# Two gate products handed from VectorE to ScalarE and GpSimd, and the last w_down tile's rounding kept on VectorE, in a quantised cross-attention and FFN kernel

### Which function is being tuned?

```python
# 8 cores; x [2,512,1024], ctx [2,1024,1024], Wg and Wu [2752,1024], Wd [1024,2752], float32
x = x + fake_quant(layernorm(x)) @ fake_quant(ctx)
y = rmsnorm(layernorm(x)) * rmsnorm_weight
q, s = quant_rows(y)                        # s = max|row| / 127, q = clip(round(y / s))
Wgq, wsg = quant_rows(Wg); Wuq, wsu = quant_rows(Wu)
gate = (q @ Wgq.T) * s * wsg.T
up   = (q @ Wuq.T) * s * wsu.T
h = silu(gate) * up
q2, s2 = quant_rows(h)
Wdq, wsd = quant_rows(Wd)
out = x + (q2 @ Wdq.T) * s2 * wsd.T
```

### What was edited?

- The gate products of chunks 4 and 5 (PSUM times row scales) are no longer made by VectorE: ScalarE copies the PSUM tile to `g_buf`, and GpSimd multiplies there.
- For the last two w_down tiles the parts' maxima are written into the words behind the staged tile, and the last part's maximum is taken over that part, the pad and those words at once; the separate reduction over the parts is gone. For that the pads are set later (they wait for one more word range to be free).
- All three parts of the last tile are rounded by VectorE; before, the middle one was GpSimd's.
- The second output group (tiles 4 and 5) is scaled by a ScalarE copy and finished by two GpSimd operations, as the first group was; the first group is stored first.
- The orders of all four engines are changed: the maxima of h over chunks 0 and 1 come after the first w_down tile, gate products come earlier among the weight tiles, tiles 6 and 7 have their maxima taken apart, w_d row scales are read later, and projections and transposes are interleaved in another way.

```diff
@@ -53,6 +53,7 @@
     CTX_CHUNK = 3
     W_BEFORE_Q = 4
     LAST = KD - 1
+    GATES_DVE = 4
     DP = I + PAD
     assert D == 2 * BANK and SK == D and KD == KS and D % PAIR == 0 and I % 2 == 0
 
...
@@ -132,6 +132,10 @@
         d_stage = [w_words[:, j * DP:j * DP + I] for j in range(KD)]
         d_padded = [w_words[:, j * DP:j * DP + I + 1] for j in range(KD)]
         d_pad = [w_words[:, j * DP + I:j * DP + I + 1] for j in range(KD)]
+        def d_part(j, n):
+
+            return w_words[:, j * DP + I + 1 + n:j * DP + I + 2 + n]
+
         early = wdT[:, :, :].rearrange("p i d -> p (i d)").bitcast(F32)
         late = CTX_CHUNK * KD * BANK
         late_slots = w_words[:, late:late + KS // 2 * SLOT].rearrange("p (s w) -> p s w", s=KS // 2)
...
@@ -310,7 +314,7 @@
                     for n in range(4):
                         cols = slice(n * I // 4, (n + 1) * I // 4)
                         sp.dma_start(d_stage[j][:, cols], src[:, cols]).then_inc(d_last_in[n], 16)
-            for n, s, value in ((1, y_made, 1), (0, y0_made, 1), (2, y_made, 2)):
+            for n, s, value in ((0, y0_made, 1), (1, y0_made, 2), (2, y_made, 1)):
                 j0, j1 = d_groups[n]
                 sp.wait_ge(s, value)
                 sp.dma_start(out_d[:, j0 * P:j1 * P], y_buf[:, j0 * P:j1 * P]).then_inc(out_stored, 16)
...
@@ -337,7 +340,7 @@
                     .then_inc(c_made, 1)
 
             def set_d_pad(j):
-                pool.wait_ge(up_mm, last_chunk_in(j * DP + I + 1) + 1)
+                pool.wait_ge(up_mm, last_chunk_in((j + 1) * DP) + 1)
                 pool.memset(d_pad[j], SCALE_MIN * Q_MAX7).then_inc(d_padded_set, 1)
 
             def round_w(i):
@@ -352,6 +355,14 @@
                     pool.tensor_scalar(w_int[0:rows(i), i % WQ, n * D:(n + 1) * D], w_floats(i)[:, n * D:(n + 1) * D],
                                        w_inv[0:rows(i), i, n:n + 1], Q_MAX7, ALU.mult, ALU.mult).then_inc(w_rounded, 1)
 
+            def weigh_gate(c):
+                cols = chunk_cols(c)
+                pool.wait_ge(gate_copied, c - GATES_DVE + 1)
+                pool.wait_ge(gate_lin, c)
+                pool.wait_ge(row_read, row_no["w", c, 0] + 1)
+                pool.tensor_tensor(g_buf[:, c % 2, 0:cols], g_buf[:, c % 2, 0:cols], w_rows[:, c % 2, 0, 0:cols], ALU.mult)\
+                    .then_inc(gate_lin, 1)
+
             def weigh_silu(c):
                 cols = chunk_cols(c)
                 pool.wait_ge(gate_act, c + 1)
@@ -381,24 +392,18 @@
                 pool.wait_ge(centred, 1)
                 pool.tensor_tensor(yw[:, :], yw[:, :], rms_b, ALU.mult).then_inc(yw_made, 1)
 
-            def round_last(g):
-                pool.wait_ge(d_coef, KD)
-                pool.wait_ge(tp_filled, turn_no["d", LAST - 2, len(parts) - 1] + 1)
-                pool.tensor_scalar(d_int[:, LAST % 2, last_cols(g)], d_stage[LAST][:, last_cols(g)], d_inv[:, LAST:KD], Q_MAX7,
-                                   ALU.mult, ALU.mult).then_inc(d_last_rounded[g], 1)
-
-            def finish_first():
-                cols = slice(d_groups[0][0] * P, d_groups[0][1] * P)
-                pool.wait_ge(y0_copied, 1)
+            def finish_y(n):
+                cols = slice(d_groups[n][0] * P, d_groups[n][1] * P)
+                pool.wait_ge(y0_copied, n + 1)
                 pool.wait_ge(row_read, row_no["d", 1] + 1)
                 pool.tensor_tensor(y_buf[:, cols], y_buf[:, cols], d_rows[:, cols], ALU.mult).then_inc(y0_scaled, 1)
-                pool.wait_ge(y0_scaled, 1)
+                pool.wait_ge(y0_scaled, n + 1)
                 pool.tensor_tensor(y_buf[:, cols], y_buf[:, cols], x_t[:, cols], ALU.add).then_inc(y0_made, 1)
 
             finish_ctx(0)
             finish_ctx(1)
+            round_w(0)
             finish_ctx(2)
-            round_w(0)
             finish_ctx(3)
             finish_ctx(4)
             finish_ctx(5)
@@ -407,8 +412,8 @@
             round_w(1)
             add_col()
             round_w(2)
+            weigh_norm()
             round_w(3)
-            weigh_norm()
             round_w(4)
             round_w(5)
             round_w(6)
@@ -420,33 +425,37 @@
             weigh_silu(0)
             round_w(12)
             round_w(13)
+            weigh_silu(1)
             round_w(14)
-            weigh_silu(1)
             round_w(15)
             round_w(16)
             round_w(17)
             round_w(18)
             weigh_silu(2)
+            round_w(19)
             set_d_pad(0)
             set_d_pad(1)
             set_d_pad(2)
             set_d_pad(3)
-            round_w(19)
             round_w(20)
             round_w(21)
             weigh_silu(3)
             round_d(0, 0)
+            weigh_gate(4)
+            round_d(0, 1)
+            weigh_gate(5)
             weigh_silu(4)
+            set_d_pad(4)
             weigh_silu(5)
-            round_d(0, 1)
             round_d(1, 0)
             round_h(0)
             round_d(1, 1)
-            set_d_pad(4)
             round_d(2, 0)
             round_d(2, 1)
+            round_d(3, 0)
             set_d_pad(5)
-            round_d(3, 0)
+            set_d_pad(6)
+            set_d_pad(7)
             round_d(3, 1)
             round_d(4, 0)
             round_d(4, 1)
@@ -454,8 +463,8 @@
             round_d(5, 1)
             round_d(6, 0)
             round_d(6, 1)
-            round_last(1)
-            finish_first()
+            finish_y(0)
+            finish_y(1)
 
         @block.scalar
         def _(act):
@@ -503,6 +512,12 @@
                     act.wait_ge(silu_made, c - 1)
                 read_rows(("w", c, 1), w_rows[:, c % 2, 1, 0:chunk_cols(c)])
 
+            def copy_gate(c):
+                cols = chunk_cols(c)
+                act.wait_ge(gate_mm, c + 1)
+                act.wait_ge(h_made, c - 1)
+                nc.scalar.activation(g_buf[:, c % 2, 0:cols], gate_up[c][:, 0, 0:cols], ACT.Copy).then_inc(gate_copied, 1)
+
             def silu(c):
                 cols = chunk_cols(c)
                 act.wait_ge(gate_lin, c + 1)
@@ -522,9 +537,9 @@
                 j0, j1 = row_groups[n]
                 read_rows(("d", n), d_rows[:, j0 * P:j1 * P])
 
-            def copy_first():
-                cols = slice(d_groups[0][0] * P, d_groups[0][1] * P)
-                act.wait_ge(down_mm, d_groups[0][1])
+            def copy_y(n):
+                cols = slice(d_groups[n][0] * P, d_groups[n][1] * P)
+                act.wait_ge(down_mm, d_groups[n][1])
                 nc.scalar.activation(y_buf[:, cols], y_flat[:, cols], ACT.Copy, scale=s2[:, 0:1]).then_inc(y0_copied, 1)
 
             def empty_last(g):
...
             silu(3)
-            read_up_rows(4)
             empty_w(20)
             empty_w(21)
+            read_up_rows(5)
+            copy_gate(4)
+            copy_gate(5)
             silu(4)
-            read_gate_rows(5)
-            read_up_rows(5)
             silu(5)
             empty_d(0, 0)
+            round_h(1)
             empty_d(0, 1)
-            round_h(1)
             empty_q2(0)
             empty_q2(1)
             empty_d(1, 0)
             empty_d(1, 1)
             empty_d(2, 0)
             empty_d(2, 1)
+            read_d_rows(0)
             empty_d(3, 0)
-            read_d_rows(0)
             empty_d(3, 1)
             empty_d(4, 0)
-            read_d_rows(1)
             empty_d(4, 1)
             empty_d(5, 0)
-            copy_first()
+            copy_y(0)
+            read_d_rows(1)
             empty_d(5, 1)
             empty_d(6, 0)
             empty_d(6, 1)
-            read_d_rows(2)
+            copy_y(1)
             empty_last(1)
             empty_last(2)
+            read_d_rows(2)
 
         @block.vector
         def _(dve):
@@ -779,14 +797,17 @@
                                         apply_absolute_value=True).then_inc(d_clamped, 1)
 
             def d_max_parts(j, landed, maxed):
+
+                dve.wait_ge(d_padded_set, j + 1)
                 for n, s in enumerate(landed):
-                    cols = slice(n * I // len(landed), (n + 1) * I // len(landed))
+                    first, end = n * I // len(landed), (n + 1) * I // len(landed)
                     dve.wait_ge(s, 16)
-                    nc.vector.tensor_reduce(d_part[:, j, n:n + 1], d_stage[j][:, cols], AX_X, ALU.max,
-                                            apply_absolute_value=True).then_inc(maxed, 1)
-                dve.wait_ge(maxed, len(landed))
-                dve.wait_ge(parts_set, 1)
-                nc.vector.tensor_reduce(d_amax[:, j:j + 1], d_part[:, j, :], AX_X, ALU.max).then_inc(d_clamped, 1)
+                    if n < len(landed) - 1:
+                        nc.vector.tensor_reduce(d_part(j, n), d_stage[j][:, first:end], AX_X, ALU.max,
+                                                apply_absolute_value=True).then_inc(maxed, 1)
+                dve.wait_ge(maxed, len(landed) - 1)
```

(138 more changed lines are left out.)

### What did one profiled run look like?

How to read it: one execution, slowest core, us unless ns; L and a number is a source line. 1 busy time by engine, 2 the same in 40 slices (tenths; PEclk the granted TensorE clock), 3 DMA queues, 4 the chain that set the end, 5 groups by cost and what they waited for, 6 DMA issues and landing times.

```text
span 135.2 us, 2267 instructions; the slowest of 8 cores (132.8 to 135.2 us)
## 1 busy us (share of the span) xinstructions
PE 82.9 (61%) x645; PEld 53.8 (40%) x651; DVE 102.5 (76%) x119; ACT 95.5 (71%) x88; POOL 94.2 (70%) x99
## 2 busy tenths in 40 slices
PE   0501197739453088459945975966990299876780
PEld 0401033204332074333624543534460289765670
DVE  0162701626899999998799799899899999999891
ACT  4303977197689482999899779487555789999940
POOL 4000379479999609999699957989636998887770
PEclk9999999965555557977997797797798556999998
DMA  3899999999999999999999999999999999940004
GB/s 16 213 305 330 342 337 349 335 337 352 366 335 318 364 347 320 349 332 352 356 305 349 349 344 286 251 383 366 323 319 325 332 340 314 331 161 9 2 0 158
DMA packets 6220, 39.21 MB, mean 290 GB/s; under 512 B 832, under 2 KB 1088, under 8 KB 2240
## 3 DMA queue, kind: packets, MB, share of 16 engines
q1 hardware_dynamic: 6208, 39.07, 86.8%
HBM read 38.54 MB, written 0.52 MB: 289 GB/s over the span
## 4 chain that ended last, share of the span: by engine, by line
DMA 30%; DVE 28%; issue 12%; POOL 10%; ACT 7%; SPq 5%; PE 4%; DVEq 1%; POOLq 0%; ACTq 0%
DMA w_slots<-w_gate_up 20%; DVE d_amax L778 11%; DMA w_words<-w_down 11%; POOL w_int L352 5%; DVE w_amax L701 5%; ACT w_words L465 4%; DVE d_part L785 3%; POOL w_slots L366 3%; PE gu L975 2%; SPq L287 2%; PE tp L901 2%; SPq L280 1%; DVE w_slots L817 1%; POOL w_slots L371 1%; DVE wdT L824 1%
## 5 line engine op out<-in xcount | busy, mean ns | idle before, releaser
L465 ACT ACTIVATE w_words<-tp 128x2048 bf16<-128x2048 int8 x21 | 38.7, 1885 | 4.0 <-PE tp L901 4.0
L701 DVE TENSOR_REDUCE w_amax<-w_slots 128x2 f32<-128x2050 f32 x12 | 27.4, 2286 | 15.3 <-DMA w_slots<-w_gate_up 15.3
L352 POOL TENSOR_SCALAR w_int<-w_slots,w_inv 128x1024 int8<-128x1024 f32 x24 | 26.5, 1119 | 2.9 <-DVE w_inv L704 2.6
L901 PE MATMUL tp<-ident,w_int 128*128 128x128 f16 x172 | 17.6, 246 | 11.6 <-POOL w_int L352 11.5
L366 POOL TENSOR_SCALAR w_slots<-w_words,d_inv 128x1536 int8<-128x1536 f32 (+1 forms) x14 | 19.6, 1412 | 3.9 <-DVE d_inv L793 3.6
L465 ACT ACTIVATE wdT<-tp 128x1536 bf16<-128x1536 int8 (+2 forms) x15 | 19.3, 1360 | 2.7 <-PE tp L901 2.7
L901 PEld LDWEIGHTS tp<-ident,w_int 128*128 128x128 f16 x172 | 13.0, 110 | 17.7 <-issue 16.6
L336 POOL TENSOR_SCALAR wdT<-wdT 128x1024 bf16<-128x1024 uint8 x8 | 8.3, 1044 | 16.9 <-ACT wdT L488 16.6
L778 DVE TENSOR_REDUCE d_amax<-w_words 128x1 f32<-128x2753 f32 x6 | 18.1, 3018 | 0.2 <-DMA w_words<-w_down 0.2
L975 PE MATMUL gu<-w_words,qT 128*128 128x512 bf16 x44 | 15.3, 497 | 0.9 <-issue 0.7
L901 PE MATMUL tp<-ident,w_slots 128*128 128x128 f16 (+1 forms) x99 | 9.5, 246 | 8.0 <-POOL w_slots L366 4.8
(11 more groups left out here) (111 smaller groups left out, 135.9 us busy)
## 6 DMA issues: line engine op xcount, KB each, us to landing
w_slots<-w_gate_up SPq DMA_DIRECT2D x12, 1024.0 KB, 21.0
w_words<-w_down SPq DMA_DIRECT2D x6, 1376.0 KB, 19.6
wdT<-w_gate_up SPq DMA_DIRECT2D x5, 1024.0 KB, 24.9
w_words<-ctx SPq DMA_DIRECT2D x4, 1024.0 KB, 15.4
w_words<-w_gate_up SPq DMA_DIRECT2D x4, 1024.0 KB, 25.2
w_words<-w_down SPq DMA_DIRECT2D x2, 688.0 KB, 18.1
w_words<-w_down SPq DMA_DIRECT2D x4, 344.0 KB, 19.2
x_t<-x SPq DMA_DIRECT2D x1, 512.0 KB, 5.6
```

The source lines that it names most:

```text
L352: pool.tensor_scalar(w_int[0:rows(i), i % WQ, n * D:(n + 1) * D], w_floats(i)[:, n * D:(n + 1) * D], w_inv[0:rows(i), i, n:n + 1], Q_MAX7, ...
L465: nc.scalar.activation(dst, turned(n, blocks, width, dt), ACT.Copy, bias=bias).then_inc(tp_emptied, 1)
L701: nc.vector.tensor_reduce(w_amax[0:rows(i), i, :], with_pads, AX_X, ALU.max, apply_absolute_value=True).then_inc(w_maxed, 1)
L901: last = nc.tensor.transpose(tp[0:cols, n % TPS, b * P:b * P + part], words[:, at:at + cols], ident16[0:part, 0:part])
```

### What were the times without the change?

| what | value |
|---|---|
| time of 3 runs | 138.13 us median (137.64 to 139.01) |
| the profiled execution's own time | 137.66 us |
| its span on the slowest core | 135.2 us (cores: 132.8 to 135.2) |
| busy of the span | PE 61%, DVE 76%, ACT 71%, POOL 70% |
| chain that ended last, by engine | DMA 30%, DVE 28%, issue 12%, POOL 10%, ACT 7% |
| six w_down maxima of whole tiles (L778) | 18.1 us busy, 3.0 us each, 0.2 us idle in front of them |
| 110 to 118 us | DVE busy 7.78 of 8.00 us, DMA share 0.96 |
| 118 to 125 us | DVE busy 6.62 of 7.00 us, DMA share 0.25 |

### What happened to the run time?

The edit cost 0.93% of the run time.

The changed kernel takes 139.40 us against 137.93 us before (medians of 13 executions each); the ratio is 1.0093, with a 95% interval of 1.0067 to 1.0120. By the ratio it is slower by 1.3 us (0.93% of 137.93; the two medians lie 1.5 us apart), where 0.4 us were to be gained, and outside the range of the forecast.

What follows compares the result with a forecast made beforehand. VectorE was taken to set the pace from the first w_down tile's arrival to the end. Terms -0.1 -0.4 +0.4 -0.1 = -0.2 us, plus perhaps 0.2 gained from earlier gate/up rounding, gave 137.7 us, range 136.5 to 138.9.

Steps and rivals of the forecast that it cites:

- The gate products: VectorE's middle stretch: 1.58 us leaves, the 1.22 us maximum over chunks 0 and 1 arrives, chunk 4 0.3 late; 0.1 gained.
- the 768 columns added to VectorE's rounding: Last w_down tile: VectorE rounds all three parts, adding about 0.85 us to its 1.97 us before its conversion starts.
- The second group's finish: End: leaving VectorE, it takes back about half of the added rounding; last product some 0.4 us later.
- the relay: Chunks 4 and 5 over ScalarE and GpSimd: chunk 4's result estimated some 0.3 us after VectorE wants it.
- earlier rounding of the gate and up tiles: Before the w_down tiles: perhaps 0.2 us gained, on top of the summed terms.
- The maxima beside the tile: Last two w_down tiles: small reduction over parts and its hop go, 0.2 us gained each, 0.4 us together.
- The last store: End of the kernel: the final store finds an empty queue, an estimated 0.1 us gained.
- The strongest way to slower: Chunks 4 and 5 over 2 us late through ScalarE and GpSimd, projections at low clock; w_down maxima shift: 139.7 us.

### Why was the prediction wrong?

**The main cause.** The kernel became 1.3 us slower because VectorE's rounding of the last w_down tile now collides with GpSimd's finishing of the output. This is the step of the prediction that failed: it put the 768 columns added to VectorE's rounding at 0.85 us, by the rate of the two roundings that VectorE did before (1.97 us for 1984 columns, which gives 0.76 us and not 0.85), and gave them no price for meeting GpSimd. They added 1.63 us, 3.60 in place of 1.97. With GpSimd's finishing taken out of the changed kernel, the same three roundings took 1.91 us and the time fell by 1.2%. With GpSimd's finishing kept but held until the roundings were over, they took 1.91 us too. (In that last kernel the second group's finish was VectorE's again, as before the change.) So all three parts cost VectorE less time alone than two parts cost it beside GpSimd before. The rate that was used came from rows that were themselves disturbed: 704 columns took 1146 ns there and 1280 columns 906 ns, which no rate per column gives. Read in time, that pair was the warning.

**What collides.** VectorE's roundings (a float32 tensor by a scalar per row, within SBUF) went at 0.53 ns a column when alone ((887 - 580) ns over 576 columns), and the 768-column one at 614 ns rose to 1617 ns beside GpSimd's two-input operations. Its two-input adds are hit as well (0.42 against 1.34 us for 256 columns). What the rows show is a wait, and not a lower rate. First before, then after, on the slowest core:

```profile
126.61 1.54 POOL L387 TENSOR_SCALAR w_slots<-w_words,d_inv 128x768 int8<-128x768 f32 x1 [0.94 <-DVE d_inv L793]
127.39 1.15 DVE L817 TENSOR_SCALAR w_slots<-w_words,d_inv 128x704 int8<-128x704 f32 x1
```

```profile
128.96 1.66 POOL L401 TENSOR_TENSOR yw<-yw,x_t 128x512 f32<-128x512 f32 x1
129.42 1.62 DVE L838 TENSOR_SCALAR w_slots<-w_words,d_inv 128x768 int8<-128x768 f32 x1
```

The first of each pair is GpSimd's operation, the second VectorE's (start us, us, what). The 704-column rounding started while GpSimd rounded the middle part, took 0.57 us more than alone, and ended 0.38 us after GpSimd's operation; the 768-column one started while GpSimd added a residual, took 1.00 us more than alone, and ended 0.42 us after it. Taken off the end, its time alone would have each begin 0.20 us before the recorded end of GpSimd's operation, and so it is, within 0.01 us, for every rounding that met one, on all cores of all profiled kernels (0.14 us for the adds). So a VectorE operation of these kinds waited for the rest of the GpSimd operation that was running when it started. In the changed kernel the three roundings waited 0.21, 1.00 and 0.46 us, together 1.67 us; before, the second of the two waited 0.57 us and the first 0.02 us.

VectorE's reductions of w_down (3.01 to 3.02 us everywhere, with GpSimd rounding at the same time or idle for a good part) and its conversion out of PSUM (1.47 us in the kernel before, with GpSimd busy nearly throughout, and 1.48 us with GpSimd idle, in the variant without its finishing) are not slowed. GpSimd pays too: its first residual add took 1.66 us beside the roundings and 1.27 us otherwise. The Trainium skill, "GPSIMD Engine Reference", Specifications, says that GpSimd's SBUF interfaces are shared with VectorE, with contention where VectorE works in a two-port mode or has two inputs in SBUF; this case's rows agree: the single-input SBUF rounding and the adds with two SBUF inputs are slowed, the reduction and the PSUM read are not. The Trainium skill, "VectorE: DVE Perf Modes", section "Mode 2×_2P", has such a float32 operation at two elements a cycle, an estimate of 0.52 ns a column at the page's 0.96 GHz; the 0.53 ns measured agree.

**The second group's finish.** The prediction let the removal of the second output group's finish from VectorE give back about half of the added rounding, so that the last product would come 0.4 us later. It came 1.50 us later (5.21 to 6.71 us behind the last reciprocal). Before, that finish ran while TensorE did the last matmuls, which ended about when it ended, so it had hidden behind them. With GpSimd's finishing taken out and no second finish on VectorE, the product came only 0.17 us earlier than before (5.04 against 5.21 us). That is the most that its removal was worth.

**The end as a whole.** The end of the change (VectorE rounds all three parts, GpSimd finishes the second group) put alone into the kernel before gave 1.0101 of the time before (1.0054 to 1.0148); the changed kernel with its old end gave 1.0002 (0.9966 to 1.0037). So the loss lies in the end, shown from both sides, to within about 0.5 us. The two parts of that end are coupled: with only the rounding given back to GpSimd the time was 1.0029 of before, since GpSimd then finished the second group late; with only the finish given back to VectorE it was 1.0070, since the roundings still ran beside GpSimd.

**The gate products.** The prediction said 0.1 us gained: the gate products leave, a maximum of h moves onto the path, the relay is a little late. From the first w_down maximum to the third it was 12.74 us before and 12.77 us after, mean of the cores: nothing, close to the forecast. Where chunk 4 came in time the stretch took 12.36 us (four cores), where it came late 13.0 to 13.4 us. The further 0.2 us that earlier rounding of the gate and up tiles was perhaps to bring do not show: with all the new orders and the old end the time was that of before, and the first w_down maximum started no earlier in any profiled kernel that had these orders.

**The maxima beside the tile.** Without the small reductions over parts 0.4 us were to be gained; 0.13 us were (20.35 to 20.22 us from the third w_down maximum to the last reciprocal). The small reduction and its hop left, but a wait came in front of the last part, which must see the earlier maxima written.

**The last store.** Forecast 0.1 us gained, measured 0.75 us (4.05 to 3.30 us from the last product to the end, medians of the cores), probably since the other stores had left earlier. This part was undersized. On the core shown, the slowest of each profiled execution, it was less: 3.74 us before and 3.30 us after.

**The strongest way to slower** that was named, the relay more than 2 us late, did not come about: the longest wait seen for it in the slowest core's trace was 1.07 us. The loss came by a way that the prediction did not weigh.

**What stays open.** The segments on a median core add up to some +0.65 us (1.50 - 0.75 - 0.13, the middle at +0.03), and 1.3 us were timed. On the core shown the last store gave back 0.3 us less than on the median one (0.44 in place of 0.75). One more part is probably TensorE's clock (below), which makes one core late and so the slowest; how often that happens in the timed executions was not measured. The rest may lie in when the first w_down tile arrives: its maximum started at 91.75 and 92.62 us (means of the cores) in the two profiled kernels with the upstream orders of before, and at 92.62 to 93.45 us in the six with the new ones. The two ranges touch, two executions with the same orders upstream differ by as much, and so a few tenths of a microsecond from the upstream orders are not excluded. With the new orders and the old end the mean span over the cores was 0.3 us longer than before in the timed executions, though the slowest core took the same time.

### What carries over to other kernels?

Before moving an operation onto an engine, ask what the neighbouring engine does in those very microseconds, and take its price from a row where that neighbour was idle; two rows of one operation whose times do not follow their sizes say that the rate is not theirs. VectorE's float32 roundings within SBUF and its two-input adds took up to three times as long when a GpSimd elementwise operation was running as they started, as they waited for its rest (up to 1.0 us here); VectorE's reductions and its read of PSUM did not, so lay the latter beside GpSimd. And work that runs on one engine while the path waits for another gives back next to nothing when it is moved away (at most 0.17 us of 1.5 us here).

### What was not expected of the hardware?

TensorE's granted clock can fall in the last microseconds. In the kernel after, core 0 of eight took 8.01 us from the last reciprocal to the last product in place of 6.71. The table by stretch (busy of PE, PEld, DVE, ACT, POOL, then granted clock, DMA share, GB/s) of that core, and then of core 1 of the same execution, which ran 1.2 us later:

```profile
125.00:127.00 2.00, 1.30 (x20) 0.97 (x17) 1.79 (x3) 1.97 (x3) 1.86 (x2) 1.00 0.00 0
127.00:129.00 2.00, 0.90 (x17) 0.85 (x15) 2.00 (x3) 0.42 (x1) 1.86 (x3) 1.00 0.23 87
129.00:131.00 2.00, 2.00 (x23) 1.91 (x21) 1.38 (x1) 1.48 (x3) 0.56 (x1) 0.58 0.31 110
131.00:133.00 2.00, 1.86 (x18) 1.61 (x16) 0.00 (x0) 0.00 (x0) 0.00 (x0) 0.57 0.02 4
```

```profile
128.00:130.00 2.00, 0.90 (x17) 0.76 (x15) 2.00 (x2) 0.40 (x2) 1.86 (x3) 1.00 0.14 54
130.00:132.00 2.00, 1.83 (x32) 1.57 (x30) 1.57 (x2) 1.67 (x3) 0.76 (x1) 1.00 0.36 130
```

While it waits for the slowed roundings, TensorE is busy for 0.90 of 2 us; behind that the clock is granted at 0.58, mostly the 1.2 GHz level, and the last matmuls take longer: 23 instructions fill 2.00 us, where the other core does 32 in 1.83 us at the full 2.4 GHz. In the profiled executions this met one core of eight after, two with the new end alone (7.81 us in place of 6.65), four with only the finish given back to VectorE (7.87 in place of 6.26), and none in the five kernels, the one before among them, whose roundings took 1.91 to 1.98 us on VectorE. The other core shown was busy for as little (0.90 us of 2) and kept its clock, so this alone does not tell which core is met. Where it happens it costs another 1.2 to 1.6 us on that core.
